# A graph network on one core: VectorE operations that run beside the gathers, cut into one-block and two-block pieces

## What was changed

The work stays the same, operation by operation and word by word; only the size of four of DVE's instructions changes.

- The addition of `messages` becomes one instruction for each block: four of 256 words for one of 1024. So does the maximum.
- The comparison of `rows_of_edges` becomes four instructions, three over two blocks and one over the seventh: 2 x (128 - q) words three times and 128 - q words once. So does the joining.
- The waits stay where they were: one behind the last part of the additions, of the comparisons and of the joins. Between the parts of one operation there is no wait.

```diff
                 at = k * BATCH % EAS
-                link(tt(g, g, EA[:, at:at + here, :], ALU.add))
-                ts(g, g, 0.0, None, ALU.max).then_inc(sm("landed5"), here)
+                for j in range(here):
+                    last = tt(g[:, j, :], g[:, j, :], EA[:, at + j, :], ALU.add)
+                link(last)
+                for j in range(here):
+                    last = ts(g[:, j, :], g[:, j, :], 0.0, None, ALU.max)
+                last.then_inc(sm("landed5"), here)
...
+            PARTS = [slice(j, min(KT, j + 2)) for j in range(0, KT, 2)]
+
...
                 if 1 <= q < P:
-                    link(tt(same3[:, :, 0:P - q], src3[:, :, q:P], src3[:, :, 0:P - q], ALU.is_equal))
-                    link(tt(first3[:, :, q:P], first3[:, :, q:P], same3[:, :, 0:P - q], ALU.max))
+                    for j in PARTS:
+                        last = tt(same3[:, j, 0:P - q], src3[:, j, q:P], src3[:, j, 0:P - q], ALU.is_equal)
+                    link(last)
+                    for j in PARTS:
+                        last = tt(first3[:, j, q:P], first3[:, j, q:P], same3[:, j, 0:P - q], ALU.max)
+                    link(last)
```

## What the kernel has to compute

```
h = bn(x @ w1.T + b1); agg = segment_sum(h[src], dst)           # layer 0, then conv, gelu, bn
out = segment_sum((x @ W)[edge dst] * w, edge src) + b           # layer 1
for W in (W1, W2, W3): x = segment_sum((x @ W)[src] * norm, dst) # layer 2, gelu between
msg = relu(x[src] + edge_attr); agg = segment_sum(msg, dst)      # layer 3, then two dense layers
```

## Where the time went without the edit

| | |
|---|---|
| median of 3 runs | 7153.05 us (7148.59 to 7160.49) |
| the profiled execution | 7147.14 us, its span 7145.1 us |
| busy share of the span | POOL 72%, PE 63%, PE's weight loads 47%, DVE 39%, ACT 11% |
| granted TensorE clock, mean | 0.81 of full speed |
| gathers | 782 in each of stages 0, 2, 3, 4 and 5 |

### Its profile

One profiled execution on the slowest core, in us unless ns is written; L12 is line 12 of the kernel. 1 busy time (PEld: TensorE's weight loads), 2 busy tenths in 40 slices (PEclk: granted clock), 3 DMA queues, 4 the chain that ended last, 5 costly groups with the idle time before them and its releaser, 6 DMA issues.

```text
span 7145.1 us, 61431 instructions
## 1 busy us (share of the span) xinstructions
PE 4514.7 (63%) x16498; PEld 3342.6 (47%) x16498; DVE 2753.2 (39%) x6124; ACT 799.2 (11%) x1766; POOL 5126.5 (72%) x4804
## 2 busy tenths in 40 slices
PE   5666779766666665555557555557555555555557
PEld 3555558544454544343345444445444443343446
DVE  7543325656555555321114111114111124444445
ACT  0000002322222223000000000000000000000002
POOL 7777760588888883777775777775777776777774
PEclk9888889988888887777778777778777776767668
DMA  3333433466666666333333333334333336666661
GB/s 94 107 116 117 140 115 122 55 71 72 71 72 71 72 71 176 104 105 105 105 105 118 105 105 105 105 105 123 105 105 105 105 100 206 194 191 195 194 195 48
DMA packets 502136, 816.97 MB, mean 114 GB/s; under 512 B 95861, under 2 KB 372081, under 8 KB 501809
## 3 DMA queue, kind: packets, MB, share of 16 engines
q0 software_dynamic: 300288, 615.29, 37.8%
q1 hardware_dynamic: 201520, 197.71, 8.5%
HBM read 658.77 MB, written 153.86 MB: 114 GB/s over the span
## 4 chain that ended last, share of the span: by engine, by line
POOL 61%; issue 23%; PE 9%; DVE 5%; DMA 3%; SPq 0%; DVEq 0%; ACT 0%; POOLq 0%; ACTq 0%
POOL ring L527 48%; POOL sums_by_src L549 13%; PE acc L680 2%; PE high L593 2%; PE acc L588 2%; DMA ring<-table_x,idx_dst 1%; PE acc L593 1%; DMA sums_by_src<-ring,E 1%; DVE H L1133 1%; DVE onehot L1250 1%; PE high L588 1%; DVE X L1281 0%; PE high L579 0%; DVE ring L1260 0%; DMA ring<-sums_by_src 0%
## 5 line engine op out<-in xcount | busy, mean ns | idle before, releaser
L680 PE MATMUL acc<-ring,onehot 128*128 x8320 | 2870.3, 506 | 1990.8 <-DVE onehot L1250 1973.8
L680 PEld LDWEIGHTS acc<-ring,onehot 128*128 128x128 f32 x8320 | 1994.9, 251 | 2828.3 <-issue 2476.9
L527 POOL DMA_INDIRECT ring<-table_g,idx_dst x2346 | 2236.4, 953 | 893.4 <-issue 713.7
L1250 DVE TENSOR_TENSOR onehot<-iota_row,dl_dst 128x512 f32<-128x512 f32 x1040 | 719.2, 692 | 2906.9 <-SPq L300 2462.1
L549 POOL DMA_INDIRECT sums_by_src<-ring,E x782 | 1208.4, 1545 | 500.3 <-ACT high L1044 262.5
L527 POOL DMA_INDIRECT ring<-table_x,idx_dst x782 | 822.5, 1052 | 270.5 <-issue 261.4
L527 POOL DMA_INDIRECT ring<-in_x_dram,idx_dst x782 | 783.6, 1002 | 257.2 <-issue 252.1
L866 PE MATMUL high<-H,ring 128*128 x1664 | 546.6, 486 | 455.2 <-ACT high L1044 444.3
L866 PEld LDWEIGHTS high<-H,ring 128*128 128x128 f32 x1664 | 376.7, 237 | 550.7 <-issue 490.0
L1547 DVE TENSOR_SCALAR ring<-acc,E 128x128 f32<-128x128 f32 x832 | 283.8, 403 | 574.5 <-PE acc L597 574.5
L1260 DVE TENSOR_TENSOR ring<-ring,E 128x1024 f32<-128x1024 f32 x196 | 240.0, 1225 | 539.8 <-DMA ring<-table_x,idx_dst 539.8
(11 more groups left out here) (275 smaller groups left out, 2861.4 us busy)
## 6 DMA issues: line engine op xcount, KB each, us to landing
E<-in_edge_attr_dram SPq DMA_DIRECT2D x781, 128.0 KB, 3.1
ring<-table_g,idx_dst POOLq DMA_INDIRECT x2346, 2.8
ring<-sums_by_src SPq DMA_DIRECT2D x36, 512.0 KB, 4.9
table_g<-H SPq DMA_DIRECT2D x36, 512.0 KB, 5.4
sums_by_src<-ring SPq DMA_DIRECT2D x2, 6272.0 KB, 38.5
ring<-in_x_dram,idx_dst POOLq DMA_INDIRECT x782, 2.8
sums_by_src<-ring,E POOLq DMA_INDIRECT x782, 3.8
ring<-table_x,idx_dst POOLq DMA_INDIRECT x782, 3.5
```

Of the source, the lines that this page charges most:

```text
L527: pool.indirect_dma_start(out=ring_v[:, b % SLOTS, 0:D], out_offset=None, in_=table[name][:, :], in_offset=bass.IndirectOffsetOnAxis(ap=id ...
L680: pe.matmul(acc4[:, ds(to, width)], onehot[:, (q * BATCH + j) % ONEHOTS, :], ring[:, ds(slot, width)], start=False, stop=True, skip_group_ ...
L1250: last = tt(onehot[:, s:s + BATCH, :], iota_row[:, :].unsqueeze(1).to_broadcast((P, BATCH, P)), dl_ap[which][:, q * BATCH:(q + 1) * BATCH] ...
```

## Measured

The kernel now needs 1.1% less time.

The changed kernel takes 7080.8 us (median of 4 runs, 7072.1 to 7088.8) against 7154.9 (7148.6 to 7160.5) before on the same chips: ratio 0.9894, 95% interval 0.9882 to 0.9906, 74 us less. The prediction was 7097, 56 less, range 7070 to 7128. The direction, the bound and the sum of stage 0 came as predicted; stage 5 gained much more.

What follows compares the result with a forecast made beforehand. POOL's pace through the gathers was taken to set the end. Savings of 33.7 us (stage 5) and 23 (stage 0) less 0.5 made 56: 7147.1 to 7091, plus 5.9 for the runs' median, 7097; range 7070 to 7128.

Steps and rivals of the forecast that it cites:

- A gather is held by what VectorE runs 0.13 us after its start: POOL's gathers: an operation begun earlier and running about 0.126 us after the start holds one; it ends 0.82 us after release.
- The slower rival: Parts without waits hold POOL out until the whole train passes: stage 5 +91 us, stage 0 +26, 7270 us; chance 0.04.
- First rival: Back-to-back maxima don't let a gather in and act as one of 0.94 us: 27 us saved, 7126 us; chance 0.09.
- VectorE's own cost: Four additions 1.45 us (+0.23), four maxima 0.94 (+0.25), stage 0 group about 3.85; hidden except 0.5 us at the last batch.
- Stage 0: Gathers of stage 0: 15, 5 and 3 us saved in its three stretches, together 23, bounds 12 and 30.
- the square rule: With random gather starts, an operation catching starts within w us costs w x w / 2 / 1.25, growing with length squared.
- Stage 5: Gathers of stage 5: excess falls from 82.7 us to 49, so 33.7 saved, bounds 5 and 46.
- one-hots 0.147: Stage 5's uncut one-hots (L1250): their term in the per-batch sum, 0.147 both before and after the change.
- the replay: One pair of stage 5 batches with parts laid on the same start: excess 0.60 us instead of 0.79, 59 us in all.
- the maxima's 0.16: Stage 5 after the change: per-batch term for gathers that maxima parts catch near their end, against 0.241 before.
- two ways of reckoning: Stage 5's excess after the change: scaled square rule 37 us, replay of a batch pair 59; 49 was taken between.
- The 0.5 us at the end: At the last batch, where cover is gone, VectorE's longer parts cost 0.5 us once.

Runs made afterwards that it cites:

- kernel 10: The changed kernel with a wait behind each part of a batch's additions and maxima: 7059.8 us, ratio 0.9870 to the kernel before.
- kernel 4: The kernel before with only the maximum cut into four parts, addition whole: 7267.3 us, ratio 1.0160.
- kernel 5: The kernel before with a PSUM-to-PSUM copy in front of stage 5's one-hots, nothing cut: 7139.7 us, ratio 0.9985.
- kernel 6: kernel 4 with a PSUM-to-PSUM copy in front of stage 5's one-hots: 7175.6 us, ratio 1.0031 to the kernel before.
- kernel 3: The kernel before with only the additions cut into four parts, maximum whole: 7112.8 us, ratio 0.9945.

## Review

### Why the prediction was right, and where it was short

- *What bounds.* POOL's issue of the gathers sets the end: shown. In L527 the change takes 23.9 us from stage 0 and 56.8 from stage 5 and adds 4.5 in between, 76.2 less in all; the span fell by 75.0.
- *A gather is held by what VectorE runs 0.13 us after its start, two-input operations included, and let in between parts.* The distance of 0.82 us behind the end stands in every trace above. But the operation must also have begun before the gather, as the prediction says of the earlier trace rows. Counted over all fourteen traces, for operations of L1250, additions, comparisons and joins that still ran 0.15 us after a gather's start: where 1155 began 0.06 to 0.14 us before the gather, no gather took 0.96 us or less; where 1892 began 0.01 to 0.12 us after its start, only 12 gathers end 0.82 us behind them. Of the maxima all 716 that began over 0.06 us before the gather held it, and 1 of the 714 that began between 0.04 before and 0.08 after its start. The slower rival (a train holds POOL out) falls with it, and kernel 10, where waits shorten no hold, says the same. The Trainium skill (SBUF — State Buffer, § Who interferes with whom) infers that two-input operations don't hold descriptor generation. That does not fit here: additions, comparisons and one-hots are of this kind, comparisons and joins held gathers for up to 0.83 us (1.78 us, POOL's longest gather in stage 0 before, less 0.95), and the additions of kernel 4 for up to 1.04.
- *First rival, maxima back to back keep a gather out.* In the changed kernel 49 gathers were held by maxima, for 3.8 us, 0.08 each. 37 of them end 0.82 us behind the first part, with the second already running: they were let in between. Refuted.
- *VectorE's own cost.* 1.43, 0.95 and a period of 3.79 us against 1.45, 0.94 and 3.85; hidden, as said. The Trainium skill's advice of 512 elements or more (VectorE: DVE Perf Modes, on the TRN2 errata) led the wrong way here, since VectorE is not what the end waits for. The trace agrees that every part costs VectorE time: three more additions took 0.20 us (1.43 less 1.23).
- *Stage 0:* 23 predicted, 23.9 measured. By stretches 15, 5 and 3 were predicted, and 18.7, 3.7 and 1.5 came: the sum is closer than its terms, which is luck in part. In the first stretch, where the square rule left 7.5 us of excess and the forecast 6, 2.2 remained; the rule does not hold there either.
- *Stage 5 is the term that was mis-sized:* 33.7 predicted, 56.8 measured, beyond its bound of 46. The step that failed is "one-hots 0.147", kept unchanged in the sum (10.9 us before and after, by the prediction's scale), and in the replay one fixed first gather of 0.11 for each pair of batches. L1250's holds were 26.3 us and fell to 5.6 with L1250 as it was. They were not a cost of its own length but for the most part the second link of a chain behind the maximum. Kernels 5 and 6, which only move the one-hots, and kernel 4 show this; kernel 3 shows that the link is there only behind a gather that ends 0.12 us after the maximum.
- *The second part that failed* is the maxima's 0.16 for gathers near their end, 11.9 us by the same scale. No gather of the changed kernel ended 0.12 us behind a maximum's part. Where a part met the end of a held gather, the part ended 0.12 us behind the gather instead (23 parts, of 0.36 or 0.49 us in place of 0.29): VectorE waited, which costs the end nothing.
- *What was luck in stage 5:* holds by additions and maxima fell by 37.3 us (56.7 less 19.4), close to the 33.7 predicted for them. That sum was a value between two ways of reckoning that gave 46 and 24, and it stood on other terms.
- The 0.5 us at the end did not show: from the last gather's start to the span's end 169.2 us before, 168.7 after.

What stays open is how far the time falls if the phases, that is where gathers fall against VectorE's operations, are chosen rather than met. No run set them directly, since the additions start when a landing comes, mostly 2.1 to 3.0 us after the end of a batch's last gather.

### What to carry to other kernels

Where GpSimd's issue of indirect DMAs sets the end, hold each gather's start and end against VectorE's operations: a fixed distance between an operation's end and the gather's names the culprit, and cutting a long operation into parts lets gathers in. Don't add up such gains part by part: a released gather starts at a fixed time after the operation that held it, so an edit that only moves an uncut operation counts too (the copy, which moves the one-hots by 0.6 us, took 9 us off L527 in kernel 5 and 93 in kernel 6), and half of a good change can cost 117 us.

### What the runs showed of the hardware

- A VectorE operation can be held in its turn. The maxima's parts of 256 words take 289 ns at the median in the changed kernel and 494 at most, and 23 of them end 0.12 us behind a gather's end; in kernel 4 it is 193. Additions don't lengthen so (419, at most 486). From one source line each (duration ns min/median/max):

```profile
L1261 DVE TENSOR_TENSOR ring<-ring,E x782: 409/419/486, 5905.2 to 6905.2; 128x256 f32<-128x256 f32 x196
...
L1264 DVE TENSOR_SCALAR ring<-ring x782: 274/289/494, 5906.6 to 6905.8; 128x256 f32<-128x256 f32 x196
```

- The copies from PSUM to PSUM of kernels 5 and 6 hold no gather: in each kernel 194 of them began over 0.06 us before a gather and still ran 0.15 us after its start, and all 194 gathers took under 0.96 us. The same holds for 85 batch-norm statistics of an SBUF tile (over all traces), which read one tensor and no PSUM.
- The kernel's own spread is wide against such effects: the changed kernel's four runs cover 16.6 us. L527's sum in a profile tells where a difference lies, but it has a spread of its own: 8.6 us in stages 2 to 4 and 4 in stages 0 and 5 with the same code there.
